# Cross-attention and low-rank feed-forward on eight cores: first LayerNorm per tile, early identity matmuls re-placed, new orders on every engine

### What does this kernel compute?

```python
def _layernorm(x, axis=-1, eps=1e-05): ...          # no gain, no bias
x = x + xattn(_layernorm(x), ctx_768, ...)          # x (2, 2048, 512), ctx (2, 77, 384)
x = x + ffn(_layernorm(x), ...)

def xattn(x, xf, ...):                              # 16 heads of 32
    xn = layer_norm(x, norm_g, norm_b)
    xfn = layer_norm(xf, tnorm_g, tnorm_b)
    q = xn @ Wq + bq; k = xfn @ Wk + bk; v = xfn @ Wv + bv
    w = softmax(einsum('bthd,bnhd->bhtn', q, k) / sqrt(32))
    return einsum('bhtn,bnhd->bthd', w, v)

def ffn(x, U1, V1, b1, U2, V2, b2):                 # 512 -> 128 -> 2048 -> 128 -> 512
    H = gelu((x @ U1) @ V1 + b1)
    return (H @ U2) @ V2 + b2
```

### What does the change do?

- The first LayerNorm's variance and reciprocal root are taken for each tile, not for two tiles at once; the fourth transposed block of each tile now signals, so the counts that the evictions wait for change.
- 21 identity matmuls become 18, written to another bank; 16 stand before the transposing of the context (13 before), 2 behind it (8 before), and the first tile's transposes go ahead of the keys.
- ScalarE asks for its exponential table first of all. The roundings of V1 and U2 (`weight_hi`, `weight2_hi`) mostly go between the query evictions.
- `key_blocks` is cut in single blocks, the second LayerNorm's aggregation gets a call of its own, and the call orders of TensorE, ScalarE, VectorE and GpSimd change. Loads and the arithmetic are as before.

```diff
-                    pe.matmul(key_bank[:, 0:P], ident[:], ident[:], start=True, stop=True)
+                    pe.matmul(bank[7][:, 0:P], ident[:], ident[:], start=True, stop=True)
...
-                    if i == 1 and c % 2 == 1:
+                    if c % 2 == 1:
...
-            warm_up(13)
+            warm_up(10)
+            warm_up(1)
+            warm_up(1)
+            warm_up(1)
+            warm_up(1)
+            warm_up(1)
+            warm_up(1)
             turn_context()
-            warm_up(8)
+            warm_up(1)
+            warm_up(1)
+            turn(0)
             keys(0)
             keys(1)
-            turn(0)
             turn(1)
             keys(2)
             project_q(0, 0)
...
             project_q(0, 3)
+            values(0)
             max_pass(0, 1, 1)
+            values(1)
             max_pass(0, 2, 0)
             max_pass(0, 2, 1)
             turn(2)
+            max_pass(0, 3, 0)
             turn(3)
-            values(0)
-            values(1)
-            max_pass(0, 3, 0)
             max_pass(0, 3, 1)
             values(2)
             project_q(1, 0)
             mean_u1()
+            project_q(1, 1)
             turn_max(0)
-            project_q(1, 1)
             max_pass(1, 0, 0)
             max_pass(1, 0, 1)
             project_q(1, 2)
...
             turn_y(0)
             weights_values(1, 0)
             weights_values(1, 1)
+            weights_values(1, 2)
             turn_back(0)
             turn_back(1)
-            weights_values(1, 2)
             weights_values(1, 3)
             down1(0)
...
-            def key_blocks():
+            def key_block(j):
                 act.wait_ge(kh_done, 1)
                 act.wait_ge(zeroed, 1)
-                for j in range(2, J):
-                    act.activation(kbd[HD * j:HD * (j + 1), :, N * j:N * (j + 1)], kh[HD * j:HD * (j + 1), :, :],
-                                   ACT.Copy).then_inc(kbd_act, 1)
+                act.activation(kbd[HD * j:HD * (j + 1), :, N * j:N * (j + 1)], kh[HD * j:HD * (j + 1), :, :],
+                               ACT.Copy).then_inc(kbd_act, 1)
 
             def turned(half):
-                act.wait_ge(xt_full, 2 * half + 1)
+                act.wait_ge(xt_full, 4 * half + 3)
...
+            exp_table()
             context()
             turned(0)
-            key_blocks()
+            key_block(2)
             query(0, 0)
             query(0, 1)
+            key_block(3)
             query(0, 2)
             query(0, 3)
             turned(1)
+            query(1, 0)
             weight_hi(0)
-            query(1, 0)
+            weight_hi(1)
             weight2_hi(0)
+            weight2_hi(1)
+            weight2_hi(2)
             query(1, 1)
+            weight2_hi(3)
             query(1, 2)
             exponent(0, 0)
             exponent(0, 1)
             query(1, 3)
             exponent(0, 2)
-            exp_table()
             exponent(0, 3)
-            lift(0, 0)
-            weight_hi(1)
-            weight2_hi(1)
+            weight_hi(2)
             exponent(1, 0)
             exponent(1, 1)
-            weight_hi(2)
-            weight_hi(3)
+            lift(0, 0)
             lift(0, 1)
             exponent(1, 2)
             exponent(1, 3)
             turned_back(0)
-            weight2_hi(2)
             turned_back(1)
-            gelu_table()
-            weight2_hi(3)
+            weight_hi(3)
             lift(1, 0)
             lift(1, 1)
+            gelu_table()
             copy_p(0)
             gelu(0, 0)
             gelu(0, 1)
...
-            def variance1(half):
-                two = slice(2 * half, 2 * half + 2)
-                for t in (2 * half, 2 * half + 1):
-                    dve.wait_ge(st1_done, t + 1)
-                    dve.bn_aggr(mv1[:, t, :], st1[:, t, :]).then_inc(mv1_done, 1)
-                dve.wait_ge(mv1_done, 2 * half + 2)
-                dve.tensor_scalar(var1[:, two], mv1[:, two, 1], 1.0 + EPS, EPS * EPS, ALU.mult, ALU.add).then_inc(ln1_var, 1)
+            def aggregate1(t):
+                dve.wait_ge(st1_done, t + 1)
+                dve.bn_aggr(mv1[:, t, :], st1[:, t, :]).then_inc(mv1_done, 1)
+
+            def variance1(t):
+                dve.wait_ge(mv1_done, t + 1)
+                dve.tensor_scalar(var1[:, t:t + 1], mv1[:, t, 1:2], 1.0 + EPS, EPS * EPS, ALU.mult, ALU.add).then_inc(ln1_var, 1)
 
             def normalise(t):
-                dve.wait_ge(ln1_rstd, t // 2 + 1)
+                dve.wait_ge(ln1_rstd, t + 1)
                 dve.tensor_scalar(xn[:, t, :], xs[:, t, :], mv1[:, t, 0:1], rs1[:, t:t + 1], ALU.subtract,
                                   ALU.mult).then_inc(norm_done, 1)
 
             def turned(half):
-                dve.wait_ge(xt_full, 2 * half + 2)
+                dve.wait_ge(xt_full, 4 * half + 4)
...
             context_stats()
             context_variance()
+            context_eps()
             stats1(0)
+            select_sums()
+            aggregate1(0)
+            variance1(0)
             context_normalise()
+            normalise(0)
             stats1(1)
-            variance1(0)
+            aggregate1(1)
+            variance1(1)
+            normalise(1)
             key_bias()
-            normalise(0)
-            normalise(1)
             turned(0)
             keys_out()
-            select_sums()
             keys_hi()
-            key_blocks()
+            key_block(0)
+            key_block(1)
+            query_lo(0, 0)
             stats1(2)
-            query_lo(0, 0)
             query_lo(0, 1)
+            aggregate1(2)
             stats1(3)
-            variance1(1)
             reduce_max(0, 0, 0)
+            aggregate1(3)
+            variance1(2)
+            query_lo(0, 2)
+            variance1(3)
+            normalise(2)
             reduce_max(0, 0, 1)
             reduce_max(0, 1, 0)
-            normalise(2)
             normalise(3)
-            query_lo(0, 2)
             reduce_max(0, 1, 1)
             query_lo(0, 3)
-            u1_sums()
             reduce_max(0, 2, 0)
             reduce_max(0, 2, 1)
             turned(1)
+            values_out()
+            u1_sums()
             reduce_max(0, 3, 0)
             reduce_max(0, 3, 1)
-            values_out()
+            u1_centred()
             query_lo(1, 0)
-            u1_centred()
+            reduce_max(1, 0, 0)
+            reduce_max(1, 0, 1)
             turned_max_copy(0)
             query_lo(1, 1)
...
-            def rstd1(half):
-                two = slice(2 * half, 2 * half + 2)
-                pool.wait_ge(ln1_var, half + 1)
-                pool.tensor_tensor(rs1[:, two], var1[:, two], mhalf[:], ALU.pow).then_inc(ln1_rstd, 1)
+            def rstd1(t):
+                pool.wait_ge(ln1_var, t + 1)
+                pool.tensor_tensor(rs1[:, t:t + 1], var1[:, t:t + 1], mhalf[:, 0:1], ALU.pow).then_inc(ln1_rstd, 1)
...
             context_rstd()
             rstd1(0)
             clear_maxima()
+            selector()
             rstd1(1)
+            rstd1(2)
+            rstd1(3)
+            weight_lo(0)
+            keys_lo()
+            weight_lo(1)
+            weight2_lo(0)
+            weight2_lo(1)
             ones_columns()
-            selector()
-            keys_lo()
-            weight2_lo(0)
-            weight_lo(0)
-            weight2_lo(1)
-            weight_lo(1)
+            weight2_lo(2)
+            bias2(0)
+            bias2(1)
             weight_lo(2)
-            bias2(0)
-            weight2_lo(2)
+            weight2_lo(3)
             rstd2(0)
-            bias2(1)
             weight_lo(3)
             bias2(2)
-            weight2_lo(3)
             bias2(3)
             rstd2(1)
```

More of the change, by code:

```diff
@@ L472, in _ @@
             turn_back(2)
+            down2_hi(0, 0)
             hidden(0, 4)
+            down2_lo(0, 0)
+            down2_hi(0, 1)
             turn_back(3)
-            down2_hi(0, 0)
-            down2_lo(0, 0)
+            down2_lo(0, 1)
             hidden(0, 5)
[L478 to L481, removed]
             down2_hi(0, 2)
@@ L484, in _ @@
             hidden(0, 6)
+            down1(1)
+            spread_rstd(1)
             down2_hi(0, 3)
@@ L490, in _ @@
             down2_hi(0, 5)
+            hidden(1, 0)
             down2_lo(0, 5)
-            hidden(1, 0)
+            down2_hi(0, 6)
             hidden(1, 1)
-            down2_hi(0, 6)
+            down2_lo(0, 6)
+            down2_hi(0, 7)
             hidden(1, 2)
-            down2_lo(0, 6)
             hidden(1, 3)
-            down2_hi(0, 7)
             down2_lo(0, 7)
+            down2_hi(1, 0)
+            down2_lo(1, 0)
             hidden(1, 4)
             hidden(1, 5)
-            down2_hi(1, 0)
-            down2_lo(1, 0)
             down2_hi(1, 1)
+            hidden(1, 6)
             down2_lo(1, 1)
-            hidden(1, 6)
             down2_hi(1, 2)
-            hidden(1, 7)
             down2_lo(1, 2)
```

(70 more changed lines are left out.)

### What does the profiler show before the change?

The page is one execution under the profiler, slowest core; times in us unless marked ns, Lnnn a source line. Parts: engine busy times, 40 slices in busy tenths (PEclk is TensorE's granted clock), DMA queues, the critical chain, the costliest instruction groups (busy, mean ns, idle before and its releaser), DMA issues.

```text
span 94.2 us, 2110 instructions; the slowest of 8 cores (92.1 to 94.2 us)
## 1 busy us (share of the span) xinstructions
PE 85.8 (91%) x693; PEld 71.4 (76%) x693; DVE 56.3 (60%) x119; ACT 44.5 (47%) x87; POOL 23.8 (25%) x34
## 2 busy tenths in 40 slices
PE   1999999999999997999877999998999999999960
PEld 1999898789468875765554597987999999988500
DVE  0326448579983646510289718998484674779460
ACT  0004445222604248299952990939988864351000
POOL 5312200055000900006905692693400000000000
PEclk9999999988889999999999999999999888888886
DMA  0978999999720000000000000000000000000235
GB/s 20 203 192 292 353 329 294 176 308 321 319 111 0 0 7 0 0 0 10 0 0 0 7 0 0 0 0 0 7 7 0 0 0 0 0 0 7 111 142 192
DMA packets 3354, 8.03 MB, mean 85 GB/s; under 512 B 502, under 2 KB 579, under 8 KB 3088
## 3 DMA queue, kind: packets, MB, share of 16 engines
q1 hardware_dynamic: 3344, 7.90, 27.7%
HBM read 6.85 MB, written 1.05 MB: 84 GB/s over the span
## 4 chain that ended last, share of the span: by engine, by line
PE 75%; DVE 9%; issue 7%; ACT 5%; POOL 1%; DVEq 0%; ACTq 0%; POOLq 0%
PE bank L246 16%; PE bank L190 8%; PE quad L388 5%; PE bank L388 4%; PE quad L408 3%; PE bank L224 3%; PE bank L369 3%; DVE x L790 3%; PE bank L373 3%; PE bank L370 3%; PE bank L215 3%; PE quad L397 2%; ACT w L561 2%; PE bank L346 2%; DVE hs L829 2%
## 5 line engine op out<-in xcount | busy, mean ns | idle before, releaser
L596 ACT ACTIVATE wv<-bank,vec 128x256 f32<-128x256 f32 x32 | 13.2, 473 | 9.6 <-DVE hs L829 7.0
L246 PE MATMUL bank<-xt,wq 128*128 128x256 f32 x64 | 16.1, 401 | 0.0
L246 PEld LDWEIGHTS bank<-xt,wq 128*128 128x128 f32 x64 | 12.4, 201 | 2.5 <-issue 1.0
L829 DVE TENSOR_TENSOR hs<-wv,hs 128x512 fp32r<-128x512 f32 x16 | 11.9, 756 | 3.7 <-ACT hs L603 3.2
L1003 POOL TENSOR_TENSOR u2s<-u,u2s 128x512 fp32r<-128x512 f32 x4 | 5.6, 1393 | 19.9 <-ACT u2s L587 19.9
L369 PE MATMUL bank<-mid,v1s 128*128 128x256 f32 x32 | 9.6, 300 | 0.7 <-ACT wv L596 0.5
L190 PE MATMUL bank<-ident 128*128 128x128 f32 x42 | 7.9, 370 | 1.9 <-POOL ident L958 1.9
L556 ACT ACTIVATE qh<-bank,vec 128x256 fp32r<-128x256 f32 x8 | 3.8, 474 | 12.0 <-PE bank L246 12.0
L373 PE MATMUL bank<-mid,v1s 128*128 128x256 f32 x32 | 9.5, 295 | 0.0
L370 PE MATMUL bank<-mid,v1s 128*128 128x256 f32 x32 | 9.4, 293 | 0.0
L561 ACT ACTIVATE w<-quad 77x1024 f32<-77x1024 f32 x8 | 7.8, 1015 | 2.9 <-PE quad L296 2.9
(11 more groups left out here) (139 smaller groups left out, 172.1 us busy)
## 6 DMA issues: line engine op xcount, KB each, us to landing
xs<-in_x SPq DMA_DIRECT2D x4, 256.0 KB, 5.9
wq<-in_Wq SPq DMA_DIRECT2D x4, 256.0 KB, 6.7
v<-in_V SPq DMA_DIRECT2D x1, 1024.0 KB, 14.0
u<-in_U SPq DMA_DIRECT2D x1, 1024.0 KB, 15.8
out<-xs SPq DMA_DIRECT2D x4, 256.0 KB, 2.1
wk<-in_Wk SPq DMA_DIRECT2D x3, 256.0 KB, 5.4
wv<-in_Wv SPq DMA_DIRECT2D x1, 768.0 KB, 9.6
u<-in_U SPq DMA_DIRECT2D x1, 256.0 KB, 11.5
```

Of the source, the lines that this page charges most:

```text
L246: mm = pe.matmul(o[:, 0:TH], wq[:, g, P * c:P * (c + 1)], xt[:, c, half_cols(half)], start=(i == 0), stop=(i == DC - 1))
L596: act.activation(h[:, n % 2, TH * i:TH * (i + 1)], h_bank[n % RING][:, TH * i:TH * (i + 1)], ACT.Gelu_apprx_tanh, bias=col["b1"][:, f:f + ...
L829: dve.tensor_tensor(hs[:, n % HOLD, 1, :], h[:, n % 2, :], hs[:, n % HOLD, 0, :], ALU.subtract).then_inc(h_lo, 1)
```

### How fast was the old version?

| | |
|---|---|
| time, median of 3 runs | 94.54 us |
| time of the profiled execution | 95.82 us |
| its span on the slowest core (core 5), and on the fastest (core 2) | 94.2 us, 92.1 us |
| busy: TensorE, VectorE, ScalarE, GpSimd | 85.8, 56.3, 44.5, 23.8 us |
| TensorE's mean granted clock, core 5 | 0.931 |
| last chain: TensorE, VectorE, issue, ScalarE | 75%, 9%, 7%, 5% |
| DMA: bytes moved, busy share from 3 to 26 us | 8.03 MB, 0.9 to 1.0 |

### What was predicted before the run?

TensorE was taken to bound the kernel, busy 85.8 of 94.2 us in the profiled core. The terms summed as 94.5 - 0.5 (early part) - 1.2 (middle) + 0.2 (clock) = 93.0 us, range 91.7 to 94.7 us.

### What happened to the run time?

The kernel now needs 3.0% less time.

| | before | after |
|---|---|---|
| median time, 5 runs each | 94.60 us (94.46 to 95.03) | 92.20 us (91.70 to 93.18) |
| ratio, 95% interval | | 0.970 (0.9655 to 0.9745) |
| profiled execution, its span | 95.82 us, 94.2 us | 92.13 us, 90.5 us |
| TensorE, VectorE, ScalarE, GpSimd busy | 85.8, 56.3, 44.5, 23.8 us | 81.9, 54.4, 44.4, 23.9 us |

What follows compares the result with a forecast made beforehand.

Steps and rivals of the forecast that it cites:

- Start, 0.5 us: Before the first projection: three fewer identity matmuls (about 0.75 us), earlier table load and first tile; 0.5 us gain counted.
- Middle, 1.2 us: TensorE's gaps in 32 to 40 and 46 to 52 us: moved weight roundings and weights-times-values group gain 1.2 us.
- Feed-forward part, 0 us: Feed-forward part: TensorE is busy 6.00 of 6.00 us, so the new order of the blocks gains nothing.
- Clock, 0.2 us given back: Feed-forward stretch at granted clock 0.81: a denser middle should let the clock fall earlier, costing 0.2 us.

### Why was the prediction right on the time and wrong in most of its terms?

**Main cause.** Two things make more than half of the gain, and neither is the new order of the feed-forward blocks. First, the first projection starts earlier, because ScalarE's 1.28 us table load no longer stands between the transposes of the context and its eviction and some of the identity matmuls that covered this wait are gone too. With the early table and three fewer identity matmuls alone the old kernel went to a ratio of 0.9909 (0.9874 to 0.9944), 0.84 us. Second, GpSimd's last rounding of U2 no longer runs over VectorE's first split and no longer holds up TensorE: put back behind the third bias, it raised the changed kernel from 0.969 to 0.9788 of the time before, 0.7 to 0.9 us, and its feed-forward part from 30.18 to 30.90 us. The whole change is worth 0.031 of 92.69 us at full clock, 2.9 us.

**The rest** was read and not run alone. At full clock the projections up to the first scores became 0.5 us shorter on core 0 (18.73 to 18.25 us) and 0.8 to 0.9 us on cores 4 to 7 (19.1 to 18.3 us); scores to hidden block became 0.1 us shorter (24.21 to 24.11 us). What the tile-by-tile LayerNorm adds to the earlier start is not shown: with the early table and three fewer identity matmuls alone the first projection started at 12.24 us in the middle of the eight cores, and in three executions with the whole new start at 11.60, 12.39 and 12.50 us.

**Time.** Forecast 93.0 us (91.7 to 94.7), measured 92.2 us; forecast gain 1.5 us, measured 2.4 us. On core 2, whose clock was the same before and after, the 2.3 us gained divide into 1.0 us at the start, 0.3 us in the projections, 0.2 us from the scores to the hidden block and 0.75 us in the feed-forward part. The forecast had 0.5, nothing, 1.2 and 0 us there, with 0.2 us given back. That the time fell into the range is partly luck: 1.0 us missing in one place was more than made up in places that were priced at less or at nothing.

**Start, 0.5 us: the right place, a wrong reason, too small.** It was priced as three identity matmuls out of TensorE's stream. Taken away alone they gave nothing (ratio 1.0011): TensorE then waited 0.78 us for the context's eviction behind the table load. The table load was named, but as an aid; it was the wait that ended last. Moving the load alone was not run; in the profile before the identity matmuls ended at 10.02 us and the keys began at 10.13 us, so it is worth about 0.1 us at most, an estimate from these two times.

**Middle, 1.2 us: mis-sized.** The gaps from 46 to 58 us were to be filled by the weights-times-values group moved ahead of two transposes. TensorE's busy time there is 10.54 us before and after, and the stretch from the first scores to the first hidden block shrank by 0.1 to 0.3 us on the eight cores. At full clock it can be cut in two. From the scores to the projection by U1 it became 0.7 us shorter (20.55 to 19.85 us), and TensorE's wait of 0.5 us for the residual is gone. From there to the hidden block it became 0.5 us longer (3.74 to 4.28 us). In the kernel before, ScalarE's copy of the product starts as soon as that projection ends (here with three fewer identity matmuls at the start, core 0):

```profile
52.30 2.00 PE L346 MATMUL bank<-xt,u 128*128 128x256 f32 x8
...
54.39 0.39 ACT L577 ACTIVATE wk<-bank 128x256 f32<-128x256 f32 x1 [0.18 <-PE bank L346]
```

In the changed kernel the load of the gelu table follows ScalarE's last eviction of the weighted values and stands in front of this copy (here with the old feed-forward orders, core 0):

```profile
50.71 1.97 PE L346 MATMUL bank<-xt,u 128*128 128x256 f32 x8
...
51.96 1.28 ACT L539 ACT_TABLE_LOAD   x1
...
53.37 0.37 ACT L583 ACTIVATE wk<-bank 128x256 f32<-128x256 f32 x1
```

The copy starts 0.69 us after the projection's end instead of 0.09 us, which is about what was lost; a kernel with the load put back was not run.

What was won in the projections was not in the forecast: at the lower clock of the profiled core (0.81 from 20 to 26 us), TensorE reached the third tile's transposes after that tile was ready, so no wait showed there; at full clock the old order waits 0.3 to 1.1 us at that place. On core 5 of the kernel with three fewer identity matmuls:

```profile
22.20 1.06 PE L207 MATMUL bank<-ident,xn 128*128 128x128 f32 x8 [1.00 <-DVE xn L741]
```

**Feed-forward part, 0 us: the step that failed.** TensorE's 6.00 of 6.00 us from 76 to 82 us was made to speak for the whole part. From 58 to 64 us it was busy 5.70 us, with a split of 1.77 us on VectorE in front of it. The stretch shrank by 0.75 us on a core whose clock was 1.00 there in both traces (30.96 to 30.21 us). The sentence "the new order of the blocks gains nothing there" is true to the letter: in the changed kernel the part takes 30.18 us with the new and 30.24 us with the old orders of TensorE, ScalarE and VectorE. The gain came from GpSimd's order, which the forecast did not price.

**Clock, 0.2 us given back: wrong sign, and not needed for the ratio.** In the traces, six of eight cores fell to 0.81 in the feed-forward part before and none after, although TensorE is busier there. But the ratio is 0.970 where the profiles show the clock falling and 0.969 where it stays near 1.00, so this fall need not be called on for the measured gain. The profiled execution of before took 95.82 us, the five timed ones 94.46 to 95.03 us; whether these had the fall is not on record. What set the fall off is open: no run of the experiments showed it.

### To carry to other kernels

Before removing filler work from a full engine's stream, find what it would wait for next: here the filler hid a table load, and taking it out paid only once the load was moved too. A GpSimd operation is priced by what VectorE does in the same microsecond: moved by one place it won 1.07 us at one VectorE instruction and lost 0.94 us at another, and only a place that met neither paid. And a busy share of one window does not speak for a stage; cut the stage by the starts of its blocks, on several cores.

### What did the runs show of the hardware?

- A GpSimd operation of 128x512 on SBUF held up VectorE instructions whose operands all lie in SBUF: a two-input subtraction took 1.77 us instead of 0.69, a cast 1.25 instead of 0.29, while statistics of 128x512 beside such an operation kept their 0.68 us. The held-up instruction ended a fixed time after GpSimd's, as if it had waited for its end: the subtraction 0.55 us after it, in the profile before (63.16 and 62.61 us) and with the rounding put back (59.39 and 58.84 us), the cast 0.15 us after it (56.49 and 56.34 us). GpSimd's own operation grew from 1.27 to 1.74 us where VectorE's residual sum was still running at its start. The Trainium skill, "SBUF — State Buffer", section "Who interferes with whom", says that a VectorE instruction with two SBUF inputs contends with a GpSimd instruction that reads SBUF, and of VectorE's 2-port mode, which a cast can enter, that whoever issues first has the shared ports for the whole instruction and the other "fully blocks". The times agree with this; in which mode the cast ran, no trace here shows.
- The granted clock fell to 0.81, below the full 2.4 GHz, on cores 0 and 1 from about 76.5 us and on cores 4 to 7 from about 72 us in the profile before, after TensorE had been busy without a gap since about 64 us; cores 2 and 3 stayed at 1.00 with the same work. The Trainium skill, "TensorE: Matmul & The Clock Gate", section "Part 1: The HAM clock gate", tells of a limit at 13/16 that takes the whole die when three of its cores run dense matmuls. The level agrees with 0.81; that it takes a whole die agrees with the earlier fall, between 16 and 19 us on all eight cores, and not with cores 0 to 3 in the later one. In the experiments the same kernel ran near 1.00 and took 92.69 and 92.87 us instead of 94.60 us.
- Loads can come late on one core, which is then the slowest. In the changed kernel the first projection waited 0.64 us for Wq on the slowest core of one profiled execution, and 2.7 us on one core of another, which then was the slowest by 3.2 us (92.7 against 89.5 us). Of the fourteen executions of the three kernels with the whole new start in the experiments, six took 91.3 to 94.5 us and the others 89.8 to 90.9 us; the 37 of the kernel before took 92.3 to 93.4 us. In each of the three that were profiled, TensorE waited 1.3 to 2.7 us for Wk or Wq on the slowest core. That the earlier start alone does this is not shown: with three fewer identity matmuls and the old start, TensorE waited 1.4 us for Wq on one core too, and five executions with the early table took 91.5 to 92.2 us.
